# Expert matmuls beside the attention in two row halves, with ten of sixteen expert passes beside it instead of fifteen

## The diff under test

Beside the attention, expert tiles are made two at a time. Each full-height matmul is split into two of 64 rows: in the first 8 steps tile A takes the upper and tile B the lower row half, in the next 8 they change places, so a pair of tiles takes 16 steps of two matmuls, written to two banks. Between the two halves TensorE waits on a semaphore that the last matmul of tile B's first half sets. One pair of tiles goes with each pair of slots, and the scores are put around its two halves. So ten passes run beside the attention, and the other six behind it in the full-height form. VectorE empties the two banks one after the other, ahead of the next slot's sums and masks. The reciprocal and the scaling of the last head pair go behind the 6th and the 12th tile of the first pass in the tail; for the first sequence they were behind the 3rd and 5th tile of the last pass. Weight loads follow the new order.

```diff
-FILL = (10, 14)
+NBETWEEN = 10
...
-    out = []
+    out = [("moe", p // 8, p % 8, tt) for p in range(NBETWEEN, 15) for tt in range(NT)]
...
-        for icol in range(2):
-            for e in range(8):
-                if (icol, e) != (1, 7):
-                    for tt in range(NT):
-                        num[(s, icol, e, tt)] = len(num)
+        for p in range(NBETWEEN):
+            for tt in range(NT):
+                num[(s, p // 8, p % 8, tt)] = len(num)
...
-        first = sum(FILL) * (m // 2) + (FILL[0] if m % 2 else 0)
-        return range(first // 8, (first + FILL[m % 2]) // 8)
+        return range(m - 1, m + 1) if m % 2 else range(0)
...
-        def experts(s):
-            for icol in range(2):
-                for e in range(8):
-                    if (icol, e) != (1, 7):
-                        for tt in range(NT):
-                            yield from group(s, icol, e, tt)
-
-        def scores(s, m):
+        def two_groups(s, j):
+
+
+            p, ta = 2 * j // NT, 2 * j % NT
+            icol, e = p // 8, p % 8
+            ld = load_no(s, "ex", icol, e)
+            g = GN[(s, icol, e, ta)]
+            if ta == 0:
+                wait_weights(ld)
+            if g >= 2:
+                t.wait_ge(s_ac, g)
+
+            def part(tt, fc, lo, start):
+                return t.matmul(P[tt % 2][:, 0:512],
+                                xnT[lo:lo + 64, fc * L + tt * 128: fc * L + (tt + 1) * 128],
+                                W[ld % 2][lo:lo + 64, fc * 512:(fc + 1) * 512],
+                                start=start and fc == 0, stop=not start and fc == NFC - 1)
+
+            for fc in range(NFC):
+                part(ta, fc, 0, True)
+                mb = part(ta + 1, fc, 64, True)
+                if fc == NFC - 1:
+                    mb.then_inc(s_hf, 1)
+                yield
+
+            t.wait_ge(s_hf, s * NSLOT // 2 + j + 1)
+            for fc in range(NFC):
+                ma = part(ta, fc, 64, False)
+                mb = part(ta + 1, fc, 0, False)
+                if fc == NFC - 1:
+                    ma.then_inc(s_mo, 1)
+                    mb.then_inc(s_mo, 1)
+                yield
+
+        def scores(s, m, kp):
             dc, win, ds = SLOTS[m]
             mg = s * NSLOT + m
-            for kp in range(2):
-                kc = ds * 2 + kp
-                off = max(0, (kc - 4 * win) * 128)
-                if mg > 0:
-                    t.wait_ge(s_ex, 2 * (mg - 1) + kp + 1)
-                for h in range(2):
-                    mm = t.matmul(P[2 + kp * 2 + h][:, off:512],
-                                  kT[h * 64:h * 64 + 64, dc * L + kc * 128: dc * L + (kc + 1) * 128],
-                                  qo[h * 64:h * 64 + 64, dc * L + win * 512 + off: dc * L + (win + 1) * 512],
-                                  start=True, stop=True)
-                mm.then_inc(s_sc, 1)
+            kc = ds * 2 + kp
+            off = max(0, (kc - 4 * win) * 128)
+            if mg > 0:
+                t.wait_ge(s_ex, 2 * (mg - 1) + kp + 1)
+            for h in range(2):
+                mm = t.matmul(P[2 + kp * 2 + h][:, off:512],
+                              kT[h * 64:h * 64 + 64, dc * L + kc * 128: dc * L + (kc + 1) * 128],
+                              qo[h * 64:h * 64 + 64, dc * L + win * 512 + off: dc * L + (win + 1) * 512],
+                              start=True, stop=True)
+            mm.then_inc(s_sc, 1)
 
         def values(s, m):
             dc, win, ds = SLOTS[m]
@@ -476,14 +500,22 @@
             t.wait_ge(s_ve, 32 * (s + 1))
             t.wait_ge(s_t4, 32 * (s + 1))
             t.wait_ge(s_wa, 2 * (s + 1))
-            fill = experts(s)
-            for m in range(NSLOT):
-                scores(s, m)
-                if m % 2 == 0 and m > 0:
+            scores(s, 0, 0)
+            for j in range(NSLOT // 2):
+                m = 2 * j
+                fill = two_groups(s, j)
+                if m > 0:
                     values(s, m - 2)
                     values(s, m - 1)
-                for _ in range(FILL[m % 2]):
+                scores(s, m, 1)
+                for _ in range(8):
                     next(fill)
+                scores(s, m + 1, 0)
+                scores(s, m + 1, 1)
+                for _ in range(8):
+                    next(fill)
+                if m + 2 < NSLOT:
+                    scores(s, m + 2, 0)
             values(s, NSLOT - 2)
             values(s, NSLOT - 1)
...
+                if m > 0:
+                    for g in done_in(m - 1):
+                        evict(s, *order[g])
                 if ds == 0 and m > 0:
                     pd, pw, _ = SLOTS[m - 1]
                     sums(s, pd, pw)
                 mask(s, m, 0)
-                ready = [order[g] for g in done_in(m)]
-                evict(s, *ready[0])
                 mask(s, m, 1)
-                for g in ready[1:]:
-                    evict(s, *g)
                 if dc > 0:
                     if WIN0[win] + ds == 6:
                         recip(s, dc - 1)
@@ -731,14 +762,17 @@
                         scale_out(s, dc - 1)
                 if s == 0 and moment_slot(m) is not None:
                     moments(1, moment_slot(m))
+            for g in done_in(NSLOT - 1):
+                evict(s, *order[g])
             sums(s, NP - 1, NWIN - 1)
             for kind, icol, e, tt in tail_steps(s):
                 if kind == "moe":
                     evict(s, icol, e, tt)
-                    if tt == (2 if s == 0 else 4):
+                    if (icol, e, tt) == (NBETWEEN // 8, NBETWEEN % 8, 5):
                         recip(s, NP - 1)
-                    if tt == (4 if s == 0 else 10):
+                    if (icol, e, tt) == (NBETWEEN // 8, NBETWEEN % 8, 11):
                         scale_out(s, NP - 1)
+                if kind == "moe" and (icol, e) == (1, 7):
                     if s == 0:
                         shift(1, tt)
                         if tt + 3 < NT:
...
-                        if p + 2 < 16:
-                            load_expert(s, (p + 2) // 8, (p + 2) % 8)
-                        else:
-                            load_expert(s, 1, 8)
-            if s == 0:
-                g.wait_ge(s_av, win_no(s, NP - 1, NWIN - 1) + 1)
-                load_v(0)
-                g.wait_ge(s_on, NP)
-                load_v(1)
-            g.wait_ge(s_mo, GN[(s, 1, 7, NT - 1)] + 1)
-            load_expert(s, 0, 8)
+                        load_expert(s, (p + 2) // 8, (p + 2) % 8)
+            for p in range(NBETWEEN, 16):
+                if p == 13 and s == 0:
+                    g.wait_ge(s_av, win_no(s, NP - 1, NWIN - 1) + 1)
+                    load_v(0)
+                    g.wait_ge(s_on, NP)
+                    load_v(1)
+                g.wait_ge(s_mo, GN[(s, p // 8, p % 8, NT - 1)] + 1)
+                if p + 2 < 16:
+                    load_expert(s, (p + 2) // 8, (p + 2) % 8)
+                else:
+                    load_expert(s, 15 - p, 8)
```

More of the change, by code:

```diff
@@ L255, in build_program @@
     s_mo = sem("mo")
+    s_hf = sem("hf")
     s_ac = sem("ac")
```

## What the kernel has to compute

```python
x = L0_attn_x                                  # (16, 2048, 1024)
xn = layernorm(x)
# attention: 16 heads of 64, rotary embedding, causal softmax
q, k, v = xn @ Wq.T + bq, xn @ Wk.T + bk, xn @ Wv.T + bv
o = softmax(causal(rope(q) * scale @ rope(k).T)) @ v
attn = o @ Wo.T + bo
# dense mixture: every token through all 8 experts, with gate weights of its own
g = softmax(xn @ gate_w + gate_b); w = where(g >= 0.1, g, 0); w = w / sum(w)
ffn = sum(w[:, e:e+1] * (xn @ expert_w[e] + expert_b[e]) for e in range(8))
return x + attn + ffn
```

## The kernel as it stood

| what | before |
|---|---|
| median time | 1880.39 us (1877.31 to 1880.9, 3 runs) |
| profiled execution, its own time | 1879.52 us |
| span of its slowest core | 1878.0 us |
| PE busy in that span | 1792.0 us (95%) |
| DVE, ACT busy | 845.0 us (45%), 894.9 us (48%) |
| chain that ended last, PE's share | 84% (expert and output matmuls at L359: 52%) |
| mean granted TensorE clock | 0.988 to 0.993 on the 8 cores |

### One profiled run, no edit

One profiled execution on the slowest core, in us unless ns is written; L12 is line 12 of the kernel. 1 busy time (PEld: TensorE's weight loads), 2 busy tenths in 40 slices (PEclk: granted clock), 3 DMA queues, 4 the chain that ended last, 5 costly groups with the idle time before them and its releaser, 6 DMA issues.

```text
span 1878.0 us, 34418 instructions; the slowest of 8 cores (1859.9 to 1878.0 us)
## 1 busy us (share of the span) xinstructions
PE 1792.0 (95%) x12018; PEld 739.7 (39%) x12018; DVE 845.0 (45%) x1492; ACT 894.9 (48%) x1560; POOL 193.5 (10%) x186
## 2 busy tenths in 40 slices
PE   3799999999999999996999999999999999999999
PEld 2433343333333333332444443333333333333344
DVE  4478533433443434444614774333444334444343
ACT  4322355556555565663520223565556565665500
POOL 1067400000000000000002662000000000000000
PEclk9899999999999999998999999999999999999999
DMA  9333521221236133214394455012112652121263
GB/s 209 115 79 90 110 93 24 55 49 35 47 94 155 35 49 48 42 35 91 81 268 123 91 111 147 13 35 35 34 25 35 151 109 27 32 35 24 38 188 135
DMA packets 104995, 150.11 MB, mean 80 GB/s; under 512 B 58880, under 2 KB 59136, under 8 KB 98176
## 3 DMA queue, kind: packets, MB, share of 16 engines
q1 hardware_dynamic: 97056, 97.18, 18.3%
q0 software_dynamic: 7776, 50.74, 16.4%
HBM read 156.07 MB, written 25.30 MB: 97 GB/s over the span
## 4 chain that ended last, share of the span: by engine, by line
PE 84%; DMA 8%; SPq 4%; DVE 2%; issue 1%; POOL 1%; ACT 0%; DVEq 0%; POOLq 0%; ACTq 0%
PE P L359 52%; PE P L382 8%; PE P L402 7%; PE P L446 6%; PE P L311 5%; PE P L410 3%; DMA part<-s_R 2%; DMA s_qo<-x 2%; DMA s_kT<-s_R 2%; SPq L972 2%; POOL s_R L874 1%; PE P L354 1%; DMA s_RS<-s_Z 1%; DMA s_qo<-s_R 1%; SPq L911 1%
## 5 line engine op out<-in xcount | busy, mean ns | idle before, releaser
L359 PE MATMUL P<-s_w,s_xnT 128*128 128x512 bf16 x4096 | 943.1, 380 | 4.6 <-DVE s_R L568 4.5
L825 ACT ACTIVATE s_Z<-P,s_negm 128x512 bf16<-128x512 f32 (+3 forms) x1280 | 692.4, 623 | 491.0 <-PE P L382 491.0
L568 DVE SCALAR_TENSOR_TENSOR s_R<-P,s_wcol,s_R 128x512 f32<-128x512 f32 x512 | 384.0, 751 | 604.0 <-PE P L359 603.4
L359 PEld LDWEIGHTS P<-s_w,s_xnT 128*128 128x128 bf16 x4096 | 374.2, 98 | 515.2 <-issue 109.4
L446 PE MATMUL P<-s_xnT,s_w 128*128 128x512 bf16 x1024 | 227.1, 379 | 9.4 <-DVE s_R L656 8.4
L402 PE MATMUL P<-s_Z,s_vh 128*32 128x512 bf16 (+3 forms) x2560 | 179.0, 350 | 0.0
L382 PE MATMUL P<-s_qo,s_kT 64*128 64x512 bf16 (+3 forms) x1280 | 173.2, 349 | 2.0 <-DVE s_aug L712 2.0
L847 POOL DMA_DIRECT2D s_w<-wex x36 | 19.2, 533 | 1336.2 <-PE P L359 1336.2
L446 PEld LDWEIGHTS P<-s_xnT,s_w 128*128 128x128 bf16 x1024 | 97.4, 98 | 136.9 <-issue 24.6
L805 ACT ACTIVATE s_XS<-s_R 128x1024 bf16<-128x1024 bf16 x32 | 33.8, 1057 | 239.8 <-POOL s_R L877 239.8
L311 PE MATMUL P<-s_Z,s_xnT 128*128 128x512 bf16 x512 | 123.2, 392 | 4.5 <-ACT s_vh L780 4.5
(11 more groups left out here) (83 smaller groups left out, 725.5 us busy)
## 6 DMA issues: line engine op xcount, KB each, us to landing
s_w<-wex POOLq DMA_DIRECT2D x36, 1024.0 KB, 9.2
s_R<-x SPq DMA_DIRECT2D x64, 256.0 KB, 5.3
s_kT<-x SPq DMA_DIRECT2D x22, 512.0 KB, 7.3
s_w<-wqk POOLq DMA_DIRECT2D x8, 1024.0 KB, 12.7
s_kT<-s_R SPq DMA_DIRECT2D x128, 64.0 KB, 2.0
s_qo<-s_R SPq DMA_DIRECT2D x128, 64.0 KB, 2.0
s_XS<-rec SPq DMA_DIRECT2D x32, 256.0 KB, 4.3
part<-s_R SPq DMA_DIRECT2D x32, 256.0 KB, 5.3
```

What stands on the lines that cost most here:

```text
L359: mm = t.matmul(bank[:, 0:512], src[:, fc * L + tt * 128: fc * L + (tt + 1) * 128], wsl[:, fc * 512:(fc + 1) * 512], start=(fc == 0 and e ...
L568: v.scalar_tensor_tensor(a, bank[:, 0:512], wcol[:, tt * 8 + e: tt * 8 + e + 1], a, op0=ALU.mult, op1=ALU.add).then_inc(s_ac, 1)
L825: a = sc.activation(pt(m, kp, h)[:, off:512], P[2 + kp * 2 + h][:, off:512], AF.Exp, bias=negm[:, c:c + 1])
```

## Measured

The kernel now needs 0.76% less time.

The changed kernel takes 1866.1 us (1858.69 to 1866.63, 4 runs) against 1878.85 us of the kernel before in the same comparison: a ratio of 0.9924, 95% interval 0.9895 to 0.9952. It is faster by about 14 us (0.8%; by the medians 12.8), where 35 were forecast. In some executions of the experiments' kernels the cores of one die ran at a lower clock and took longer: the medians quoted there are over all executions, which moves them by 1.0 us at most, and the ratios leave those out.

What follows compares the result with a forecast made beforehand. TensorE, never free through both attention stretches, was taken as the bound. Gains of 48 and 15 us (63), against 22 for the handover and perhaps 6 for half passes, net about 35 us faster: 1845 us, 1810 to 1888 for 8 in 10.

Steps and rivals of the forecast that it cites:

- Changes of form: TensorE in both attentions: of about 0.45 us a pair of slots, 0.3 goes; 160 pairs, 48 us gained.
- The rival of the forecast: Half-height expert steps: two weight loads not hidden, 0.245 us instead of 0.215, 77 us back, about 1922 us; slower 0.19.
- Handover of two banks at once: Behind diagonal values in the attention: about 64 pairs wait some 0.35 us for two evictions, 22 us lost.
- Wait between the half passes: Between the two half-height expert passes beside the attention: the wait may cost 6 us more.
- The tail: Behind the attention: last heads' reciprocal and scaling get a longer stretch, against TensorE's 14.8 us wait; 15 us back.

## Looking back

### Why the forecast was too high

The forecast was 1845 us, 35 us faster; the change gave 14. The main cause is a wait that the forecast's sum put at nothing. Beside the attention VectorE multiplies each finished head pair with the reciprocals of its sums, which go through memory first. The change made the slots of the attention shorter (a slot is one pair of heads, 512 queries and two key blocks), and VectorE came to that multiplication before the reciprocals were back. With the multiplication six slots later and nothing else moved, called late scaling here, the changed kernel took 1848.57 us, 17.5 us less than the 1866.1 of the change itself. The same edit in the kernel before gave only 5 us (1875.27 against 1880.4).

- **The missing term.** Before, VectorE came to the multiplication 22.2 us after the reciprocals were ready; a slot took 3.8 us. The change made a slot 2.9 us, and VectorE came after 16.6. The way to memory and back took up to 28 us in both kernels, where half the accumulators are stored and the other half loaded. So the wait at its worst place in the first attention went from at most 5.7 us to 6.5 to 11.6 us a core. The expert banks lie behind it in VectorE's queue, so TensorE stood too, up to 8.2 us at a time, and after one wait of 7 us the granted clock was 0.50, 1.2 GHz, over the next 3.7 us. On the core that was slowest, late scaling took 21.3 us out of its two attentions (470.3 and 474.0 became 460.8 and 462.2), on the quickest one 5.6. The metric is the slowest core.
- **Changes of form: sized rightly.** Before, a pair of slots without diagonal blocks had five changes between matmuls of another form, at about 0.11 us each: three between full-height experts and 64-row scores, one into the 32-column values and one out of them. The change takes the three away. The forecast took 0.3 us a pair, 48 us over 160 pairs. Freed of the handover, by emptying only half the columns of each bank, an attention took 450.2 us, with 138.2 for the five expert passes that moved behind it 588.4, against 607.7 before: 19.3 us for each of the two sequences, 39 in all; with the 11 us of the half-pass wait below, 50. Undoing the row halves alone, on top of late scaling and in the new order with its four changes between experts and scores, cost 31 us (1880.02 against 1848.57). The Trainium skill, page "TensorEngine Tiling (Array Packing)", section "Key Properties", says that changing the tiling mode drains TensorE. This trace agrees in so far as a change costs about 0.11 us (8 full-height steps between scores fill 1.83 us, 8 half-height ones 1.73), which is this case's number and not the page's; that draining is the reason, no run here shows.
- **The rival of the forecast did not happen.** Two weight loads a step might not have been hidden under half-height matmuls, with 0.245 us a step, a figure that no row gave. Eight half-height steps filled 1.73 us, 0.216 each, as at full height.
- **Handover of two banks at once: sized rightly.** Both banks fill together and must be emptied before the next pair. Forecast 22 us, because the two evictions outlast the short values behind diagonal blocks. With late scaling and only half of each bank emptied the kernel took 1827.29 us, 21.3 less than with late scaling alone, and the wait at that place fell by 0.42 us.
- **Wait between the half passes: too small, a minor miss.** TensorE's second half pass waits for the last matmul of the first. Forecast 6 us. In the 64 pairs with diagonal scores 0.16 us of score streaming fill 0.32 to 0.33, some 0.17 lost in each: 11 us, read from the timeline and not tried by a run.
- **The tail: right, if a little high.** Forecast 15 us, measured 12 (the stretch between the attentions, less the moved passes, fell from 310.2 to 298.1 us as the mean of the cores). TensorE's wait there for normalised rows, 14.8 us before on its slowest core, is gone. Putting the last head pair's reciprocal and scaling and the load of the value weights back to the tail's start cost that stretch 16.8 us.
- **A smaller term that was missing too.** With two matmuls for one, the changed kernel has 5,121 more instructions. In the attentions of the eight cores TensorE stopped 8 times for 1.0 to 4.3 us without a semaphore that ended it, each time until 0.8 to 1.5 us after a 16 KB transfer of instructions had ended; the kernel before had no such stop. With late scaling ten such stops, 21 us over the eight cores, are most of the 4 us a core by which the two attentions still exceed what their undisturbed pairs add up to. That TensorE waits there for its instructions is read from the traces; no run tried it.

The step that failed is the list of the sum's terms. It has a wait for the reciprocals only in the tail, where it counts it as a gain, and takes TensorE to be never free beside the attention. The trace of the kernel before showed otherwise: in the fifth head pair of the first attention VectorE waited 4.0 to 5.7 us for reciprocals on six of the eight cores, and the slots about to be shortened were what kept that wait small. The forecast did not ask which distances counted in slots shrink in time when the slots get shorter.

The size of the rest can be checked. With late scaling in both kernels, so that the wait in the attentions is out of both, the change is worth 26.7 us (1848.57 against 1875.27), not 35. The terms as measured come to that: 50 for the forms, less 21 for the handover and 11 for the half passes, and 12 for the tail, are 30; less these 4, 26. Of the 21 us by which the forecast was too high, about 12.5 are the missing wait (17.5, less the 5 that the kernel before already paid), and the others are these smaller misses.

### What to carry to other kernels

When a change makes a repeated stage shorter, list everything that is scheduled a fixed number of stages after a transfer was sent: its time shrinks with the stage, and a wait that was small or hidden can grow on an engine that the bottleneck depends on. Look for that wait in the trace before, in every stage and on every core: here it stood there with 5 us. Keep work that waits for a memory round trip away from the place in an in-order queue where it holds up the emptying of banks, or give it several stages more. And a saving in TensorE's changes of form can be read beforehand from a timeline: compare what n matmuls fill alone with what they fill between stages of another form, and count the changes in the old order and in the new.

### What the runs showed of the hardware

Pairs of 64-row matmuls of different tiles, in the two row halves and with a weight load each, kept the pace of one full-height matmul, 0.216 us a step of 512 columns, over every stretch of eight steps. On the slowest core of the changed kernel an 8 KB transfer to memory, with a median of 6.1 us to landing, took 17.1 us in one place where a 1 MB weight load had been issued beside it and accumulator loads and stores were under way; how much of that each of them caused was not separated.

In the attentions of the changed kernel, and of the same with the multiplication six slots later, TensorE stopped 18 times for 1.0 to 4.3 us without a semaphore that ended it (eight cores each), 13 times in the middle of a run of matmuls. In 17 of these a 16 KB transfer of the kind "instruction" had ended 0.8 to 1.5 us before the matmul that ended the stop. The kernel before, with 5,121 instructions fewer, had no such stop.
